# The waits ahead of a bank of the PSUM ring in a fused attention and feed-forward kernel

**Trace summary.** One profiled execution on the slowest core, in us unless ns is written; L12 is line 12 of the kernel. 1 busy time (PEld: TensorE's weight loads), 2 busy tenths in 40 slices (PEclk: granted clock), 3 DMA queues, 4 the chain that ended last, 5 costly groups with the idle time before them and its releaser, 6 DMA issues.

```text
span 879.4 us, 13186 instructions
## 1 busy us (share of the span) xinstructions
PE 818.0 (93%) x4329; PEld 499.1 (57%) x4330; DVE 486.0 (55%) x904; ACT 343.0 (39%) x652; POOL 327.7 (37%) x250
## 2 busy tenths in 40 slices
PE   5999988999999999999999999999669999999996
PEld 2444354545545454545554446755336999998554
DVE  2887767766675757675672377656112433432442
ACT  2545354555646455655646321121001333333101
POOL 2100044366665555465666843302730000000670
PEclk9999999999999999999999999999979999999999
DMA  3015600000000000000002002590520232222440
GB/s 109 25 37 173 216 1 1 13 13 13 13 3 13 12 14 13 13 13 13 13 13 73 13 25 61 194 308 31 197 84 15 88 95 89 89 94 68 125 137 24
DMA packets 55253, 55.99 MB, mean 64 GB/s; under 512 B 11810, under 2 KB 50340, under 8 KB 55204
## 3 DMA queue, kind: packets, MB, share of 16 engines
q1 hardware_dynamic: 50980, 46.96, 17.0%
q0 software_dynamic: 3072, 8.39, 2.9%
q10 hardware_dynamic: 1152, 0.00, 0.1%
HBM read 36.60 MB, written 18.67 MB: 63 GB/s over the span
## 4 chain that ended last, share of the span: by engine, by line
PE 78%; DVE 6%; issue 5%; POOL 4%; another core or an unknown queue 2%; ACT 2%; DVEq 2%; DMA 1%; ACTq 0%; POOLq 0%
PE bank L840 11%; PE bank L705 10%; PE bank L983 10%; PE bank L814 10%; PE bank L1048 10%; PE bank L768 6%; PE bank L998 5%; PE bank L1057 5%; PE bank L823 3%; POOL acc L639 2%; PE bank L894 2%; PE bank L752 2%; PE bank L849 1%; PE bank L1038 1%
## 5 line engine op out<-in xcount | busy, mean ns | idle before, releaser
L1160 ACT ACTIVATE prob<-bank,zero 128x512 f32<-128x512 f32 x256 | 160.2, 687 | 127.0 <-PE bank L823 121.3
L1361 DVE TENSOR_REDUCE mx<-bank 128x1 f32<-128x512 f32 x256 | 164.9, 686 | 61.5 <-PE bank L768 59.1
L639 POOL TENSOR_TENSOR acc<-acc,prob 128x1024 f32<-128x1024 f32 x64 | 152.2, 2378 | 30.1 <-ACT prob L1160 23.0
L840 PE MATMUL bank<-prob,vn 128*64 128x512 f32 x576 | 134.2, 601 | 0.6 <-DVE on L1426 0.6
L983 PE MATMUL bank<-xfT,w12s 128*128 128x512 f32 x256 | 115.9, 598 | 1.8 <-DVE yn L1509 1.1
L681 POOL DMA_INDIRECT slot_result<-slot_results,posi x32 | 30.6, 956 | 176.8 <-DMA slot_results<-yo 163.1
L1048 PE MATMUL bank<-xsT,w_slot 128*128 128x128 f32 x752 | 91.9, 275 | 1.0 <-ACT xsT L1250 1.0
L1048 PEld LDWEIGHTS bank<-xsT,w_slot 128*128 128x128 f32 x752 | 89.2, 191 | 6.0 <-ACT xsT L1250 1.6
L998 PE MATMUL bank<-w3s,gsh 128*128 128x256 f32 x256 | 64.7, 397 | 17.5 <-DVE gsh L1493 17.5
L645 POOL TENSOR_TENSOR acc<-acc,tail 128x1024 f32<-128x1024 f32 x16 | 38.0, 2376 | 115.1 <-DVE tail L1409 115.1
L1240 ACT ACTIVATE sil<-bank 128x512 f32<-128x512 f32 x32 | 18.9, 597 | 156.3 <-PE bank L983 107.2
(11 more groups left out here) (161 smaller groups left out, 1088.1 us busy)
## 6 DMA issues: line engine op xcount, KB each, us to landing
w12r<-in_L_ffn_routed_w SPq DMA_DIRECT2D x32, 256.0 KB
slot_rows<-zrow SPq DMA_DIRECT2D x47, 128.0 KB, 1.9
xsl<-slot_rows SPq DMA_DIRECT2D x47, 128.0 KB, 2.0
slot_results<-yo SPq DMA_DIRECT2D x47, 128.0 KB, 1.7
w3r<-in_L_ffn_routed_w SPq DMA_DIRECT2D x16, 256.0 KB
rec<-row_sum_reciprocals SPq DMA_DIRECT2D x28, 128.0 KB, 2.9
xin<-in_x SPq DMA_DIRECT2D x16, 128.0 KB, 2.1
w12s<-in_L_ffn_shared_w SPq DMA_DIRECT2D x2, 1024.0 KB, 7.0
```

The lines of the kernel that those rows point to most:

```text
L639: g.tensor_tensor(acc[:, m % 2, :, :], acc[:, m % 2, :, :], prob[:, (n + kt) % PROBS, :, :], ALU.add).then_inc(summed, 1)
L840: last = mm_(bank[O_BANK][rows, :], vn[:, kt, b, (2 * j + h) * DH:(2 * j + h + 1) * DH], prob[:, n % PROBS, h, :], start=(kt == 0), stop=( ...
L1160: a(prob[:, n % PROBS, h, :], bank[2 * (n % 2) + h][:, :], ACT.Exp, bias=bias).then_inc(probs_ready, 1)
L1361: v.tensor_reduce(mx[:, h, t, c:c + 1], ring_bank(u)[:, :], AX.X, ALU.max).then_inc(ring_used, 1)
```

**Timings so far.**

| what | value |
|---|---|
| time, median of 3 runs (lowest to highest) | 879.34 us (878.54 to 879.36) |
| time of the profiled execution | 881.1 us |
| its span, first to last instruction | 879.4 us |
| mean granted TensorE clock | 0.987 |
| PE busy | 818.0 us (93%) |
| DVE busy | 486.0 us (55%) |
| ACT busy | 343.0 us (39%) |
| POOL busy | 327.7 us (37%) |
| matmuls of maximum rounds, L768 | x256, 63.7 us busy |
| idle time of PE just before them | 14.8 us, 9.6 of it put down to DVE's maxima |
| idle time of PEld just before their weight loads | 77.7 us, 47.5 of it put down to DVE's maxima |
| DVE's maxima, L1361 | x256, 164.9 us busy, 686 ns each |

**Task.**

```python
# b = 2, n = 64 (x), m = 1024 (latents), 8 heads of 64
q = layer_norm(latents) @ Wq
k, v = split(concatenate([layer_norm(x), layer_norm(latents)], axis=1) @ Wkv)
q, k, v = map(to_heads, (q, k, v))
q = l2norm(q) * q_scale
k = l2norm(k) * k_scale
sim = einsum('bhid,bhjd->bhij', q, k) * SCALE
sim = where(full_mask, sim, max_neg)
attn = softmax(sim, axis=-1)          # needs the row maximum and the row sum
out = einsum('bhij,bhjd->bhid', attn, v)
return layer_norm(out.reshape(b, m, INNER) @ Wo)
...
x = x + attention(...)
x = x + mixture_of_experts(layernorm(x))
```

**Modification.** Before, PE's `ring_slot` waits twice for each bank from the ring: for the count of banks that DVE has released, and, once a row sum stands far enough back in the ring, for the count of sums that ACT has kept. A maximum round takes two banks, so it waits up to four times. Now `ring_slot` waits once, on the one count by which the bank's last content was released, and `ring_two` takes both banks of a round: one wait for `ring_used`, at the value of the later bank, and a wait for `sum_kept` only where one of the two banks held a row sum. All matmuls, transposes and reductions and their order stay as they are.

```diff
         def ring_slot(*key):
 
             u = ring_at[key]
-            if u >= RING:
-                wait(pe, ring_used, ring_freed(u + 1 - RING))
-                wait(pe, sum_kept, ring_kept(u + 1 - RING))
+            old = u - RING
+            if old >= 0:
+                if ring_order[old][0] == "sum":
+                    pe.wait_ge(sum_kept, ring_kept(old + 1))
+                else:
+                    pe.wait_ge(ring_used, ring_freed(old + 1))
             return ring_bank(u)
+
+        def ring_two(i, r):
+
+            u = ring_at[("piece", i, r, 0)]
+            old = max(u - RING, 0), u + 1 - RING
+            for o in old:
+                if ring_order[o][0] == "sum":
+                    pe.wait_ge(sum_kept, ring_kept(o + 1))
+            if any(ring_order[o][0] != "sum" for o in old):
+                pe.wait_ge(ring_used, ring_freed(old[1] + 1))
+            return ring_bank(u), ring_bank(u + 1)
 ...
         def piece_round(i, r):
 
             p, b = i % 2, i // (PAIRS // B)
-            two = [ring_slot("piece", i, r, h) for h in range(2)]
+            two = ring_two(i, r)
```

**Forecast.** PE's stream of scores, maximum rounds and value products, tied to DVE through the ring, was taken as the bound. Dropped waits give 86 x 0.11 = 9.5 us, other effects about cancelling: 870 us, range 865 to 875.

**Outcome.** New time over old: 0.9826, so faster.

The kernel after takes 864.83 us (median of 4 runs) against 879.35 us before (median of 4): a ratio of 0.9826, with a 95% interval of 0.9809 to 0.9843. That is 1 - 0.9826 = 1.7% faster, or 15 us; 870 us had been forecast, with 865 as the lower end. One of the four runs was a slow one, 1046.49 us at a granted clock of 0.749: it is left out of the ratio, and the median of the other three is 863.99 us.

The account below looks back on a forecast made before the run.

Parts of the forecast that it names:

- the rounds carry the gain: In PE's maximum rounds: about 0.11 us back per round; lost waits of transposes and sums about cancel against DVE running full.
- the later stages would follow unchanged: After the attention stages: all of the gain lies on PE's path, and the later stages simply follow PE.
- rounds right behind the value products hide their waits: Rounds following the twelve value products (2.73 us, no gap) start as soon as these have passed, so they gain nothing.
- DVE is already full at 1.34 us a round: In the maximum rounds: seven maxima in 4.71 us mean 1.35 us for two, so DVE allows no faster round.
- dropping the second wait for DVE's count gives next to nothing: In each maximum round: dropping the wait for the first bank gives next to nothing, since DVE is full.
- 86 rounds: Rounds that gain: about 13 of 17 in each of six stages and some 8 in the first; 9.5 us in all.
- the 0.11 us: Per round, PE's time to step over waits on kept sums, above all the last, between DVE's release and weight load.
- The way to end slower: DVE full in each burst, its divisions and tails late: 14.6 us lost against 9.5 gained, 884 us; chance 0.03 for slower.
- The stall on maxima behind DVE's other work: PE's stall on maxima, 1.04 us before, would recur twice more in each of seven stages if the kernel ended slower.

**Why the prediction missed, and what was right in it.**

**The main cause of the measured gain is that PE has no wait-only instruction left to finish between DVE's release of a bank and its next maximum round.** The pace of PE's stream was set by a loop through the ring of banks: matmul, first maximum on DVE, release, next round. From the release to the next weight load PE took 215 ns (the median by the trace's semaphore times), and after the change 43 ns; the rest of the loop stayed at 1.24 us. Merely swapping the order, so that the release is waited for last, with every wait kept (13186 instructions as before), took 864.41 us, a ratio of 0.9812 to before; the change itself gave 0.9826. So it was the place of the waits, not their number. (Seven rounds that reuse the bank of a row sum still have one such instruction after the change.)

**Right: the direction, the place and the kind of cost.** The forecast said that a round costs PE time behind DVE's release, that the rounds carry the gain, and that the later stages would follow unchanged. All of the span's gain but 0.6 us lies between the first and last stage heads (350.9 us before, 336.0 us after), the 413.9 us behind them did not change, and with the rounds alone changed the kernel took 863.32 us. That rounds right behind the value products hide their waits also held: twelve products and the round behind them stayed at 2.73 and 2.72 us.

**Wrong: "DVE is already full at 1.34 us a round", and with it that dropping the second wait for DVE's count gives next to nothing.** The forecast divided a merged row of seven maxima, 4.71 us, by seven, and took 0.67 us for the fastest that DVE can do. That was the pace at which PE delivered them in a stretch where a round, with its score slot, took 1.34 us with two waits, and short waits are not shown inside a merged row. The trace of before had the better row: two maxima in 1.29 us, so that with 0.68 us for the last they started 0.61 us apart, after which DVE sat idle for 0.16 us until PE's next matmul. Two maxima therefore need 1.22 us of DVE, and not 1.34. After the change a round takes 1.28 us and eight maxima fit in 5.13 us. With the second wait for DVE's count put back in the order of before, a round took 1.34 us and the kernel 869.61 us, a ratio of 0.9872 against 0.9826 for the change: the difference, 4.0 us, is the term that the forecast put at nothing, and without it the kernel stands at the 870 us that had been forecast.

**The sum, mended.** The forecast counted 86 rounds in which PE feels the wait for DVE's release, at 0.11 us each, the difference between 1.45 us with four waits and 1.34 us with two: 9.5 us. At 1.45 - 1.28 = 0.17 us the same 86 rounds would give 14.6 us, against 15 us measured by the ratio (14 to 17 by its interval), but that they agree so well is partly luck. By the distances of weight loads in the two traces, 56 rounds gained about the full amount, 9.1 us together; 26 rounds, nearly all of them with a fifth wait and their waits packed otherwise, gained 3.2 us; 12 rounds of the first stage, with two waits, gained 0.5 us; and 2.0 us came from all others: 14.8 us. So the count was near, the term per round was too small by a third, and not every round was worth the whole term.

**Right in part: which waits cost.** The forecast laid the 0.11 us on the waits for kept sums, as time to step over them behind the release. The kernel that drops those and keeps both waits for DVE's count in the order of before, 869.61 us, is 11 us faster than the kernel before, which took 880.62 us beside it, against 9.5 us forecast. But they cost that only because they were packed behind the release; standing ahead of it, in the swapped order, they and the older wait for DVE cost nothing.

**The way to end slower did not come about.** The stall on maxima behind DVE's other work did not recur or grow: in the later stage it was 1.04 us before and 0.92 us after, and PE's idle time ahead of the rounds that is put down to DVE's maxima went from 9.6 to 7.6 us.

**What holds a round at 1.28 us now** is still the loop. Its four parts add up to the round (512 + 23 + 703 + 43 = 1281 ns), and two rounds with no slot between them, where PE idles for 0.78 us, take 1.28 us as well. DVE is not full: the first maximum of a round starts 0.68 us (median) after the second of the round ahead, where two in a row start 0.61 us apart. PE's own stream is nearly as long: the last matmuls of the slot start at 281.62 us, such matmuls follow one another at 0.23 us, and the next round starts at 281.86 us, so that, as an estimate, only about 0.01 us is left. Whether a still shorter loop would gain anything is not settled, as no run here shortened it further.

**What to carry to other kernels.**

And before calling an engine full, look for its shortest distance of starts in rows that show idle time beside them: a merged row without idle time can simply run at its producer's pace.

**What the hardware showed that was not expected.**

A wait cost PE more here when an instruction of its own held it. From a release on which PE was waiting, it was 43 ns to the weight load where the weight load itself held the wait, 104 ns where a wait-only instruction held it, and 215 ns where a second wait-only instruction, with conditions met long ago, stood behind that one (medians). The steps of 61 and 111 ns are those of a round with its score slot, from 1.28 to 1.34 and to 1.45 us. Yet these instructions count as no busy time and have no row in the timeline; their records in the trace last 51 ns each. The Trainium skill gives, in "Advanced Engine Details and Errata", section "Miscellaneous Facts", 50 to 100 ns for reading a semaphore's value from a sequencer. The two steps lie within that range and just above it, but that this reading is what the time went on, no run shows.
